# Transformer passes of a small hybrid network: a new order of work on five queues, with t1 in two copies and the layer norm's reciprocal root in the chain of q and k

## The chip, the core and the metric

One core of a Trainium2 chip runs the whole program as one launch. TensorE (PE; PEld is its weight load), VectorE (DVE), ScalarE (ACT), GpSimd (POOL) and SyncE (SP) each work through a queue of their own in order and meet by semaphores. The metric is the device time of one execution in microseconds.

## The reference

The input is x of 2 sequences with 1024 tokens of 128 features. Cut to what matters here:

```python
x = x + 0.5 * L0_ffn(layernorm(x))      # transformer pass a: 6 layers
x = x + L0_attn(layernorm(x))           # gated recurrence over 1024 steps
x = x + 0.5 * L0_ffn(layernorm(x))      # transformer pass b, the same weights
x = x + 0.5 * L1_ffn(layernorm(x))      # experts, 2 of 20
x = x + L1_attn(layernorm(x))           # full attention
x = x + 0.5 * L1_ffn(layernorm(x))

def L0_ffn(x):
    for i in range(6):
        x = attn_layer(shift_tokens(x), ...) + x   # shift_tokens: half of the features one token later
        x = ffn_layer(shift_tokens(x), ...) + x

def attn_layer(x):                      # 16 heads of 64
    q, k, v = split(x @ Wqkv)
    q, k = l2norm(q) * qs, l2norm(k) * ks          # then rotary with a length scale
    sim = (q @ k.T) * 8                 # windows of 32: a token sees its own and the one before
    return softmax(where(mask, -big, sim)) @ v @ Wo

def ffn_layer(x):
    a, gate = split(layernorm(x) @ W1 + b1)
    return a * gelu(gate) @ W2 + b2     # inner width 341
```

## The kernel before

Each transformer pass handles 6 layers x 2 sequences x 8 tiles of 128 tokens, N = 96 tiles in a row. Each engine has its own program (`tensor_program`, `vector_program`, `scalar_program`, `pool_program`), a loop over i in which the order of calls is written out by hand: `new` = i is the tile whose q and k are projected and rotated, `now` = i - 1 the one that is scored, `old` = i - 2 the one whose values are made and whose probabilities are transposed, `last` = i - 3 the one that is attended and added. The feed-forward takes two tiles at once (group g), begun in an even iteration and ended two later.

The steps of a tile, with the lines of the profile:

- `project_q` (L374) and `project_k` (L381): PE, four instructions of 512 columns each into the two banks `qk`, one after the other. ScalarE squares them (L745, L751) into `sq`. VectorE multiplies `qk` by the two rotary tables (`rotate`, L601 into `t1`, L603 into `t2`), sums the squares over each head (L625, L628) and takes the reciprocal roots in 12 small steps (`rsqrt_steps`, L85 to L91, the Newton chain). POOL adds the two products (L908 for q, L912 for k) and scales by the root (L917, L922).
- `turn_q`, `turn_k` (L390, L398): PE transposes q and k into the two banks `sc`, ScalarE copies them out (L758 into `QT`, L767 into `KT` in four copies); POOL's `move_k` (L903) takes the last window of the tile before into `KT`.
- `score` (L407 the mask, L411 64 small products) again into `sc`. VectorE's `largest` takes the maximum (L640) and subtracts it into `probs` (L645), ScalarE takes the exponential (L773), VectorE the row sums (L654) and their reciprocal (L661), POOL multiplies (L929).
- `values` (L432, four products a tile) and `turn_probs` (L444, two) share one bank `vp`; after each of the six ScalarE copies the bank out (L779 into `Vw`, L785 into `PT`) before the next can be written. `attend` (L458) is 64 small products; its result is copied (L791), transposed (L465) and added by VectorE (`residual`, L669).

The feed-forward of a group in two banks `fa`, `fb`: POOL shifts (`shift_rows`, L939, L941), PE transposes (`rows`, L496), VectorE takes mean and variance (L674, L677), copies the variance out (L679), has a Newton chain of its own on two columns, and normalises (L685); PE transposes back (`back`, L502), ScalarE scales (L811), PE makes the gates (L513), ScalarE the gelu (L821), PE the linear half (`lins`, L521), VectorE multiplies (L696), PE contracts (L528), VectorE adds (`finish`, L705).

In iterations 6 to 11 of a layer's 16 the weights of the next layer are made ready: PE's `turn_weights` (L476, two) and `join_weights` (L488, four) go through `vp` at the end of its iteration, ScalarE copies them out (L797, L803), and POOL makes four rotary tables (L877). SP's loads run through the pass, one layer ahead.

`t1` and `t2` hold q and k of one tile (2048 columns): `rotate_q` waits until the q transposes of the tile before are done (`q_turned`), `rotate_k` for the k ones. `probs` is there twice, `sc`, `vp`, `fa` and `fb` once.

Of the kernel before, what the change touches and what calls it, by code (L numbers as in the profile page):

```python
# [309 lines left out]
class TransformerSemaphores:  # L310
    def __init__(self, sem, nm):
# [26 lines left out]
        self.f_var, self.f_newton, self.f_xn, self.f_flipped = (  # L338
            sem(nm + "_f_var"), sem(nm + "_f_newton"), sem(nm + "_f_xn"), sem(nm + "_f_flipped"))
# [17 lines left out]

def tensor_program(pe, c, s, N):
# [6 lines left out]
    t1 = c.t1  # L365
# [18 lines left out]
    def turn_q(n):  # L384
        pe.wait_ge(s.q_scaled, n + 1)
        if n:
            pe.wait_ge(s.centred, 2 * n)
        for half in range(2):
            for k in range(half * HALF, (half + 1) * HALF):
                last = pe.transpose(sc[:, k * P:(k + 1) * P], t1[:, k * P:(k + 1) * P], c.ident[:, :])  # L390
            last.then_inc(s.q_turned, 1)

    def turn_k(n):
        pe.wait_ge(s.k_scaled, n + 1)
        for half in range(2):
            pe.wait_ge(s.qt_ready, 2 * n + half + 1)
            for k in range(half * HALF, (half + 1) * HALF):
                last = pe.transpose(sc[:, k * P:(k + 1) * P], t1[:, INNER + k * P:INNER + (k + 1) * P], c.ident[:, :])  # L398
# [18 lines left out]
    def values(n, w):  # L417
# [73 lines left out]
    def rows(g):  # L491
        pe.wait_ge(s.fx_ready, 2 * g + 2)
        if g:
            pe.wait_ge(s.f_x, g)
        for j in range(GROUP):
            last = pe.transpose(fa[:, j * P:(j + 1) * P], c.fx[:, j * P:(j + 1) * P], c.ident[:, :])  # L496
        last.then_inc(s.f_rows, 1)

    def back(g):
        pe.wait_ge(s.f_xn, GROUP * (g + 1))  # L500
        for j in range(GROUP):
            last = pe.transpose(fa[:, GCOLS + j * P:GCOLS + (j + 1) * P], c.fxn[:, j, :], c.ident[:, :])  # L502
        last.then_inc(s.f_flipped, 1)

    def gates(g):
# [3 lines left out]
        if g:  # L509
            pe.wait_ge(s.f_prod, 3 * g)  # L510
        for i, (at, w) in enumerate(FFC):
            out = (fb[0:w, 0:GCOLS], fb[0:w, GCOLS:], fa[0:w, 0:GCOLS])[i]
# [3 lines left out]
    def lins(g):  # L516
        layer = group_place(g)[0]
        pe.wait_ge(s.f_gelu, 3 * g + 3)
        for i, (at, w) in enumerate(FFC):
            out = (fb[0:w, 0:GCOLS], fb[0:w, GCOLS:], fa[0:w, GCOLS:])[i]  # L520
# [3 lines left out]
    def contract(g):  # L524
        layer = group_place(g)[0]
        pe.wait_ge(s.f_prod, 3 * g + 3)
        for i, (at, w) in enumerate(FFC):
            last = pe.matmul(fa[:, 0:GCOLS], c.W2[layer % 2][0:w, i, :], c.fh[0:w, i, :], start=(i == 0), stop=(i == 2))  # L528
# [7 lines left out]
    for i in range(N + 6):  # L536
# [3 lines left out]
        if new < N:  # L540
            project_q(new)
        if 0 <= now < N:
            turn_q(now)
        if 0 <= last < N:
            attend(last)
        if 0 <= old < N:
            values(old, 0)
        if 0 <= now < N:
            turn_k(now)
        if 0 <= last < N:  # L550
            turn_output(last)
        if 0 <= old < N:
            values(old, 1)
        if even and 0 <= g - 1 < G:
            lins(g - 1)
        if not even and 0 <= g < G:
            back(g)
        if new < N:
            project_k(new)
        if 0 <= old < N:  # L560
            turn_probs(old, 0)
        if 0 <= now < N:
            score(now)
        if 0 <= old < N:
            turn_probs(old, 1)
            values(old, 2)
        if even and 0 <= g - 1 < G:
            contract(g - 1)
        if not even and 0 <= g < G:
            gates(g)  # L570
        if 0 <= old < N:
            values(old, 3)
        if even and 0 <= g < G:
            rows(g)
# [8 lines left out]
def vector_program(dve, c, s, N):  # L583
# [4 lines left out]
    t1, t2, sq = c.t1, c.t2, c.sq  # L588
# [7 lines left out]
    def rotate(i, n, prod):  # L596
# [4 lines left out]
        dve.tensor_tensor(heads(t1[:, part]), heads(qk), table[:, 2 * i, t * DH:(t + 1) * DH].unsqueeze(1).to_broadcast([P, HEADS, DH]),  # L601
                          ALU.mult).then_inc(prod, 1)
        dve.tensor_tensor(t2[:, part].rearrange("p (h a d) -> p h a d", a=2, d=DH // 2), swapped(qk),  # L603
# [3 lines left out]
    def rotate_q(n):  # L607
        dve.wait_ge(s.table, 4 * (tile_place(n)[0] + 1))
        dve.wait_ge(s.q_sq, n + 1)
        if n:  # L610
            dve.wait_ge(s.q_turned, 2 * n)
            dve.wait_ge(s.q_sum, n)
        rotate(0, n, s.q_prod)

    def rotate_k(n):
        dve.wait_ge(s.k_sq, n + 1)
        if n:
            dve.wait_ge(s.k_turned, 2 * n)
            dve.wait_ge(s.k_sum, n)
# [7 lines left out]
    def squares_k(n):  # L627
        dve.tensor_reduce(c.ssq[:, HEADS:], heads(sq[:, INNER:]), AX.X, ALU.add).then_inc(s.k_ssq, 1)  # L628

    def norms(n):  # L630
        dve.wait_ge(s.q_ssq, n + 1)
        dve.wait_ge(s.k_ssq, n + 1)
# [1092 lines left out]
```

## Time and profile before

| | us |
|---|---|
| median of 3 runs | 8010.39 (8007.4 to 8014.43) |
| profiled execution | 8002.75 |
| its span, first to last instruction | 8001.0 |
| first residual addition (L669) of pass a to the last | 120.1 to 2300.4 |
| the same of pass b | 5345.3 to 7527.0 |

Over the span PE is busy 74% of the time, VectorE 74%, ScalarE 39% and POOL 30%; the recurrence between the passes, in which POOL is idle, takes nearly 3000 us of it. Two passes with 96 tiles each can be read as a period: the time between two residual additions of neighbouring tiles. The busy time of an engine over such a stretch says how much of the period it could fill, and the waits and the timeline which instruction released which. Matmul rows of one group are merged in the timeline (x4, x8, x64), and the time stands for the whole group.

### The profile page before, as it was taken

Reading aid. Unit: us, or ns where it says so; the run is one execution under the profiler, and the core shown is the slowest. Engines: PE = TensorE matmul, PEld = TensorE weight load, DVE = VectorE, ACT = ScalarE, POOL = GpSimd, SP = SyncE. Lnnn points to the kernel's source line nnn. Section 1 sums busy time; section 2 is a strip of 40 time slices with the busy share of each in tenths; the row PEclk is TensorE's granted clock in tenths of the full one; section 3 lists DMA queues with packets and bytes.
Section 4 is the critical chain, followed back from the end, with each engine's and each line's share of the span. In section 5 each row is a group of like instructions: output and inputs, shape, how many; then the busy total and the mean of one; then the engine's idle time right before and its main releaser. Section 6 shows DMA issues by size and latency. Waiting matters only on the chain. (4 is left out here: it accounts for less than half of the span.)

```text
span 8001.0 us, 181736 instructions
## 1 busy us (share of the span) xinstructions
PE 5922.6 (74%) x65140; PEld 4101.7 (51%) x65140; DVE 5921.2 (74%) x27619; ACT 3146.3 (39%) x7946; POOL 2435.5 (30%) x2297
## 2 busy tenths in 40 slices
PE   6888888888866666666666666668888888888687
PEld 3444444444446565655656565634444444444444
DVE  5777777777757777777777777767777777777566
ACT  3555555555532222222222222235555555555311
POOL 4555555555510000000000000035555555555200
PEclk9999999999975555555555555579999999999888
DMA  1000000000000000000000000000000000000000
GB/s 41 1 15 12 4 12 4 12 4 1 1 4 2 2 2 2 2 2 2 2 2 2 2 2 2 2 27 1 15 4 12 12 4 12 4 1 2 8 2 12
DMA packets 31493, 50.74 MB, mean 6 GB/s; under 512 B 2191, under 2 KB 24426, under 8 KB 28906
## 3 DMA queue, kind: packets, MB, share of 16 engines
q1 hardware_dynamic: 30158, 38.45, 1.5%
q8 instruction: 526, 8.62, 0.5%
q14 instruction: 397, 3.25, 0.1%
q10 hardware_dynamic: 412, 0.42, 0.0%
HBM read 37.81 MB, written 1.05 MB: 5 GB/s over the span
## 5 line engine op out<-in xcount | busy, mean ns | idle before, releaser
L1157 PE MATMUL g_bank<-hbuf,Wgates 128*128 128x2 f32 x2048 | 601.0, 363 | 1031.1 <-DVE hbuf L1245 977.7
L1157 PEld LDWEIGHTS g_bank<-hbuf,Wgates 128*128 128x128 f32 x2048 | 513.2, 311 | 1146.9 <-DVE hbuf L1245 1092.6
L1265 POOL TENSOR_TENSOR xB<-hbuf,xA 128x32 f32 x64 | 16.4, 256 | 2859.7 <-DVE hbuf L1245 2859.7
L1199 ACT ACTIVATE tg<-g_bank 128x2 f32<-128x2 f32 x1024 | 176.1, 172 | 1697.1 <-PE g_bank L1157 1697.1
L1219 DVE TENSOR_SCALAR sg<-es 128x4 f32<-128x4 f32 x1024 | 173.8, 170 | 554.1 <-ACT es L1201 554.1
L1169 PE MATMUL e_bank<-tg,Weg 128*128 128x2 f32 x2048 | 579.3, 352 | 0.0
L1141 PEld LDWEIGHTS s_bank<-hparts,Wparts 128*128 128x128 bf16 x12288 | 570.7, 117 | 0.0
L1169 PEld LDWEIGHTS e_bank<-tg,Weg 128*128 128x128 f32 x2048 | 515.1, 312 | 0.0
L1141 PE MATMUL s_bank<-hparts,Wparts 128*128 128x2 bf16 x12288 | 469.4, 165 | 0.0
L1236 DVE SCALAR_TENSOR_TENSOR no<-ex,iso,fno 128x1 f32<-128x1 f32 x2048 | 351.1, 212 | 3.7 <-issue 1.6
L1255 DVE SCALAR_TENSOR_TENSOR cn<-ex,sg,fcn 128x1 f32<-128x1 f32 x2048 | 352.1, 214 | 0.0
L912 POOL TENSOR_TENSOR t1b<-t1b,t2b 128x1024 f32<-128x1024 f32 x96 | 226.6, 2360 | 357.1 <-DVE t2b L603 357.1
L912 POOL TENSOR_TENSOR t1a<-t1a,t2a 128x1024 f32<-128x1024 f32 x96 | 226.6, 2360 | 353.5 <-DVE t2a L603 353.5
L917 POOL TENSOR_TENSOR t1b<-t1b,rnormb 128x1024 f32<-128x1024 f32 x96 | 182.5, 1901 | 432.1 <-DVE rnormb L91 432.1
L917 POOL TENSOR_TENSOR t1a<-t1a,rnorma 128x1024 f32<-128x1024 f32 x96 | 182.4, 1900 | 432.1 <-DVE rnorma L91 432.1
L779 ACT COPY Vwa<-banksa 128x512 f32<-128x512 f32 x384 | 224.0, 583 | 225.5 <-PE banksa L432 223.0
L779 ACT COPY Vwb<-banksb 128x512 f32<-128x512 f32 x384 | 224.0, 583 | 224.0 <-PE banksb L432 221.5
L1141 PE MATMUL o_bank<-hparts,Wparts 128*128 128x2 bf16 x6144 | 305.5, 165 | 0.0
L1208 ACT ACTIVATE ex<-e_bank 128x2 f32<-128x2 f32 x1024 | 176.9, 173 | 324.9 <-PE e_bank L1169 324.9
L908 POOL TENSOR_TENSOR t1a<-t1a,t2a 128x1024 f32<-128x1024 f32 x96 | 226.2, 2356 | 233.5 <-DVE t2a L603 229.6
L908 POOL TENSOR_TENSOR t1b<-t1b,t2b 128x1024 f32<-128x1024 f32 x96 | 226.2, 2357 | 233.4 <-DVE t2b L603 229.5
L390 PE MATMUL banksb<-ident,t1b 128*128 128x128 f32 x768 | 122.2, 310 | 219.2 <-POOL t1b L917 219.2
(579 smaller groups left out, 17371.6 us busy)
## 6 DMA issues: line engine op xcount, KB each, us to landing
Wqk0a<-in_L_ffn_Wqkv SPq DMA_DIRECT2D x3, 1024.0 KB
Wva<-in_L_ffn_Wqkv SPq DMA_DIRECT2D x6, 512.0 KB, 6.0
Woa<-in_L_ffn_Wo SPq DMA_DIRECT2D x6, 512.0 KB, 7.3
Wqk1a<-in_L_ffn_Wqkv SPq DMA_DIRECT2D x3, 1024.0 KB
Wqk0b<-in_L_ffn_Wqkv SPq DMA_DIRECT2D x3, 1024.0 KB
Wvb<-in_L_ffn_Wqkv SPq DMA_DIRECT2D x6, 512.0 KB, 6.0
Wob<-in_L_ffn_Wo SPq DMA_DIRECT2D x6, 512.0 KB, 7.2
Wqk1b<-in_L_ffn_Wqkv SPq DMA_DIRECT2D x3, 1024.0 KB
```

The lines of the kernel that those rows point to most:

```text
L779: act.copy(c.Vw[:, NW * (n % 2) + w, :], vp).then_inc(s.v_ready, 1)
L908: pool.tensor_tensor(t1[:, 0:INNER], t1[:, 0:INNER], t2[:, 0:INNER], ALU.add).then_inc(s.q_sum, 1)
L912: pool.tensor_tensor(t1[:, INNER:], t1[:, INNER:], t2[:, INNER:], ALU.add).then_inc(s.k_sum, 1)
L917: pool.tensor_tensor(heads(t1[:, 0:INNER]), heads(t1[:, 0:INNER]), c.rnorm[:, 0:HEADS].unsqueeze(2).to_broadcast([P, HEADS, DH]), ALU.mult ...
L1141: last = pe.matmul(out, Wparts[:, gate, w_part, :], hparts[:, h_part, :], start=False, stop=(w_part, h_part) == LAST_TERM, skip_group_chec ...
L1157: pe.matmul(g_bank[j][:, s * B:(s + 1) * B], Wg[:, 3, 1, :], h, start=False, stop=True, skip_group_check=True).then_inc(g_done, 1)
L1169: pe.matmul(e_bank[j][:, s * B:(s + 1) * B], Weg[:, :], tg[:, :], start=False, stop=True, skip_group_check=True).then_inc(e_done, 1)
L1199: act.activation(tg[:, :], g_bank[j][:, s * B:(s + 1) * B], ACT.Tanh).then_inc(tg_ready, 1)
L1208: act.activation(ex[:, :], e_bank[j][:, s * B:(s + 1) * B], ACT.Exp).then_inc(ex_ready, 1)
L1219: dve.tensor_scalar(sg[:, :, :], es[:, :, :], 1.0, None, ALU.add).then_inc(sg_done, 1)
L1236: last = dve.scalar_tensor_tensor(out=no[:, b:b + 1], in0=ex[:, b:b + 1], scalar=iso[:, b:b + 1], in1=fno[:, b:b + 1], op0=ALU.mult, op1=A ...
L1255: last = dve.scalar_tensor_tensor(out=cn[:, 1, b:b + 1], in0=ex[:, b:b + 1], scalar=sg[:, 0, b:b + 1], in1=fcn[:, 1, b:b + 1], op0=ALU.mul ...
```

## The change

The four programs get a new order of calls, and the semaphores' values follow it. In one iteration, with E for even and O for odd iterations only:

```
PE    project_q(new) values(old,0) turn_output(last) O:gates(g) turn_probs(old,0) project_k(new) turn_q(now)
      turn_probs(old,1) E:rows(g) values(old,1) turn_k(now) E:contract(g-1) values(old,2) values(old,3)
      score(now) attend(old) O:lins(g) E:back(g) weights
DVE   row_sums(old) invert(old) E:multiply(g-1) rotate_q(new) residual(last) squares_q(new) rotate_k(new)
      E:statistics(g) squares_k(new) norms(new) largest(now) E:normalise(g) E:finish(g-1)
ACT   exponent(old) O:scale(g) square_q(new) take_values(old,0) take_probs(old,0) square_k(new) take_q(now)
      take_probs(old,1) take_values(old,1) take_k(now) E:variance(g) take_values(old,2) take_values(old,3)
      O:gelu(g) take_output(old) weights
POOL  norm_probs(old) E:shift_rows(g) add_q(new) shift(new+1) add_k(new) move_k(new) norm_q(new) norm_k(new) tables
```

Exponential, row sums, reciprocal and scaling of the probabilities move from `now` to `old`, one iteration later; `attend` moves from `last` to `old`, one earlier. `t1` is there twice, by the tile's parity. `t2` shrinks to one half, which q and k share: `rotate_k` waits for POOL's `add_q` of its own tile, `rotate_q` for `add_k` of the tile before. The feed-forward's variance goes by ScalarE into two more columns of `ssq`, so that the tile's Newton chain (34 columns) serves it too, and `normalise` reads the root from `rnorm`; its own chain, L679 and 12 steps, is taken out. `rows` and `back` change banks with the linear half and the contraction (`fa` and `fb`). After each gelu ScalarE runs one exponential of a single column. SP's program with all its loads is unchanged. The loop runs to N + 7.

```diff
@@ tensor_program
-                last = pe.transpose(sc[:, k * P:(k + 1) * P], t1[:, k * P:(k + 1) * P], c.ident[:, :])
+                last = pe.transpose(sc[:, k * P:(k + 1) * P], c.t1[n % 2][:, k * P:(k + 1) * P], c.ident[:, :])
...
-        if w == 1 or w == 3:
+        if w == 1:
+            pe.wait_ge(s.pt_ready, 2 * n + 2)
+        if w >= 2:
             pe.wait_ge(s.v_ready, 4 * n + w)
-        if w == 2:
-            pe.wait_ge(s.pt_ready, 2 * n + 2)
...
         if pc == 0:
-            pe.wait_ge(s.v_ready, 4 * n + 2)
+            pe.wait_ge(s.v_ready, 4 * n + 1)
...
     def rows(g):
         pe.wait_ge(s.fx_ready, 2 * g + 2)
         if g:
+            pe.wait_ge(s.f_prod, 3 * g)
...
+    def back(g):
+        pe.wait_ge(s.f_xn, GROUP * (g + 1))
+        if g:
             pe.wait_ge(s.f_x, g)
...
@@ vector_program
     def rotate_q(n):
         dve.wait_ge(s.table, 4 * (tile_place(n)[0] + 1))
         dve.wait_ge(s.q_sq, n + 1)
         if n:
-            dve.wait_ge(s.q_turned, 2 * n)
-            dve.wait_ge(s.q_sum, n)
+            dve.wait_ge(s.k_sum, n)
+        if n >= 2:
+            dve.wait_ge(s.q_turned, 2 * (n - 1))
...
     def rotate_k(n):
         dve.wait_ge(s.k_sq, n + 1)
-        if n:
-            dve.wait_ge(s.k_turned, 2 * n)
-            dve.wait_ge(s.k_sum, n)
+        dve.wait_ge(s.q_sum, n + 1)
+        if n >= 2:
+            dve.wait_ge(s.k_turned, 2 * (n - 1))
...
+    def norms(n, g):
+
+        if n < N:
+            dve.wait_ge(s.q_ssq, n + 1)
+            dve.wait_ge(s.k_ssq, n + 1)
+        if g is not None:
+            dve.wait_ge(s.f_var, g + 1)
         if n:
-            dve.wait_ge(s.q_scaled, n)
-            dve.wait_ge(s.k_scaled, n)
-        rsqrt_steps(dve, s.newton, n * NEWTON, c.ssq[:, :], c.rnorm[:, :], c.ntmp[:, :], 1e-24, 0.0)
+            dve.wait_ge(s.q_scaled, min(n, N))
+            dve.wait_ge(s.k_scaled, min(n, N))
+        rsqrt_steps(dve, s.newton, norm_runs(n, N), c.ssq[:, :], c.rnorm[:, :], c.ntmp[:, :], 1e-24, 0.0)
...
-        dve.wait_ge(s.f_aggr, GROUP * (g + 1))
-        dve.tensor_copy(c.fvar[:, :], c.fmv[:, :, 1]).then_inc(s.f_var, 1)
-        dve.wait_ge(s.f_var, g + 1)
-        rsqrt_steps(dve, s.f_newton, g * NEWTON, c.fvar[:, :], c.frstd[:, :], c.ftmp[:, :], 0.0, 1e-5)
+
+    def normalise(g, n):
+        dve.wait_ge(s.newton, norm_runs(n, N) + NEWTON)
...
@@ scalar_program
+        act.activation(c.scrap[:, :], c.ones[:, 0:1], ACT.Exp).then_inc(s.table_loaded, 1)
+
+    def variance(g, n):
+
+        act.wait_ge(s.f_aggr, GROUP * (g + 1))
+        act.wait_ge(s.newton, norm_runs(n, N))
+        act.activation(c.ssq[:, 2 * HEADS:], c.fmv[:, :, 1], ACT.Identity, bias=c.eps[:, :]).then_inc(s.f_var, 1)
...
@@ pool_program
-        pool.tensor_tensor(t1[:, 0:INNER], t1[:, 0:INNER], t2[:, 0:INNER], ALU.add).then_inc(s.q_sum, 1)
+        t1 = c.t1[n % 2][:, 0:INNER]
+        pool.tensor_tensor(t1, t1, t2[:, :], ALU.add).then_inc(s.q_sum, 1)
...
@@ transformer
-        c.t1, c.t2, c.sq = (sb(x + nm, [P, 2 * INNER]) for x in ("t1", "t2", "sq"))
-        c.ssq, c.rnorm, c.ntmp = (sb(x + nm, [P, 2 * HEADS]) for x in ("ssq", "rnorm", "ntmp"))
+        c.t1 = [sb(f"t1{i}" + nm, [P, 2 * INNER]) for i in range(2)]
+        c.t2, c.sq = sb("t2" + nm, [P, INNER]), sb("sq" + nm, [P, 2 * INNER])
+        c.ssq, c.rnorm, c.ntmp = (sb(x + nm, [P, 2 * HEADS + GROUP]) for x in ("ssq", "rnorm", "ntmp"))
```

## Rows read from the trace of the kernel before

**Rows 1.** one source line: its count, ns shortest/median/longest, first and last start

```profile
L669 DVE TENSOR_TENSOR xB<-banksa,xA x96: 276/283/294, 120.1 to 2300.4; 128x128 f32<-128x128 f32 x96
```

**Rows 2.** busy time by stretch (PE, PEld, DVE, ACT, POOL, clock, DMA, GB/s)

```profile
1200.00:1400.00 200.00, 167.14 (x1857) 98.23 (x1857) 151.24 (x296) 106.58 (x168) 108.36 (x101) 0.95 0.01 4
```

**Rows 3.** waits, 600 to 2200 us: total, times, longest

```profile
POOL t1a L917 <- DVE rnorma L91: 314.6, 69, 5.3
```

**Rows 4.** timeline (start, duration): the feed-forward's Newton, beside POOL and alone

```profile
806.02 1.90 POOL L922 TENSOR_TENSOR t1a<-t1a,rnorma 128x1024 f32<-128x1024 f32 x1
806.22 1.73 DVE L679 COPY fvara<-fmva 128x2 f32<-128x2 f32 x1
813.01 1.22 DVE L601 TENSOR_TENSOR t1a<-banksa,rl0a 128x1024 f32<-128x1024 f32 x1
...
2306.69 0.17 DVE L679 COPY fvara<-fmva 128x2 f32<-128x2 f32 x1
2309.26 0.73 DVE L685 TENSOR_SCALAR fxna<-banksa,fmva,frstda 128x128 f32<-128x128 f32 x2
```

**Rows 5.** timeline: single hand-overs of the chain

```profile
815.41 1.98 PE L381 MATMUL banksa<-Wqk0a,xq1a 128*128 128x512 f32 x4 [1.35 <-DVE t2a L603]
...
883.32 1.88 PE L381 MATMUL banksa<-Wqk0a,xq0a 128*128 128x512 f32 x4
883.52 1.26 DVE L696 SCALAR_TENSOR_TENSOR fha<-banksa,cols,fga 128x256 f32<-128x256 f32 x3 [2.19 <-PE banksa L521]
885.24 1.02 ACT L751 ACTIVATE sqa<-banksa 128x1024 f32<-128x1024 f32 x1 [1.56 <-PE banksa L381]
...
888.58 0.58 ACT L785 COPY PTa<-banksa 128x512 f32<-128x512 f32 x1 [1.83 <-PE banksa L444]
889.31 1.06 PE L432 MATMUL banksa<-Wvo0a,xq2a 128*32 128x512 f32 x8 [0.77 <-ACT PTa L785]
890.30 1.56 PE L528 MATMUL banksa<-fha,W21a 128*128 128x256 f32 x6
...
912.74 1.21 DVE L640 TENSOR_REDUCE mxa<-banksa 128x16 f32<-128x1024 f32 x1
915.31 1.06 ACT L773 ACTIVATE probs0a<-probs0a 128x1024 f32<-128x1024 f32 x1
...
919.18 1.22 DVE L654 TENSOR_REDUCE rsum0a<-probs0a 128x16 f32<-128x1024 f32 x1
920.43 0.25 DVE L661 RECIPROCAL rinv0a<-rsum0a 128x16 f32<-128x16 f32 x1
...
926.62 1.09 PE L398 MATMUL banksa<-ident,t1a 128*128 128x128 f32 x8
927.37 2.39 ACT L767 COPY KT1a<-banksa 64x512 f32<-64x512 f32 x4
...
1012.47 1.16 PE L488 MATMUL banksa<-Woa,WvTa 64*128 64x128 f32 x8 [0.70 <-ACT Vwa L779]
1016.64 1.02 ACT L745 ACTIVATE sqa<-banksa 128x1024 f32<-128x1024 f32 x1
1018.49 0.29 ACT L791 COPY ata<-banksa 128x128 f32<-128x128 f32 x1
...
2273.02 0.59 PE L407 MATMUL banksa<-mask,identb 128*128 128x512 bf16 x2
2275.57 1.23 DVE L640 TENSOR_REDUCE mxa<-banksa 128x16 f32<-128x1024 f32 x1 [1.91 <-PE banksa L411]
```

**Rows 6.** timeline: POOL's addition of k and its two moves

```profile
912.97 2.35 POOL L912 TENSOR_TENSOR t1a<-t1a,t2a 128x1024 f32<-128x1024 f32 x1 [2.55 <-DVE t2a L603]
...
924.94 0.85 POOL L903 COPY KT1a<-KT0a 64x256 f32<-64x256 f32 x2
```

**Rows 7.** a slow k projection in the timeline, and its stretch's granted clock

```profile
676.47 3.41 PE L381 MATMUL banksa<-Wqk1a,xq3a 128*128 128x512 f32 x4 [1.82 <-DVE t2a L603]
...
676.50:679.50 3.00, 3.00 (x4) 1.16 (x5) 1.24 (x2) 0.00 (x0) 2.86 (x3) 0.56 0.02 5
```

More of the change, by code:

```diff
@@ L541, in tensor_program @@
             project_q(new)
+        if 0 <= old < N:
+            values(old, 0)
+        if 0 <= last < N:
+            turn_output(last)
+        if not even and 0 <= g < G:
+            gates(g)
+        if 0 <= old < N:
+            turn_probs(old, 0)
+        if new < N:
+            project_k(new)
         if 0 <= now < N:
             turn_q(now)
-        if 0 <= last < N:
-            attend(last)
         if 0 <= old < N:
-            values(old, 0)
+            turn_probs(old, 1)
+        if even and 0 <= g < G:
+            rows(g)
+        if 0 <= old < N:
+            values(old, 1)
         if 0 <= now < N:
             turn_k(now)
-        if 0 <= last < N:
-            turn_output(last)
+        if even and 0 <= g - 1 < G:
+            contract(g - 1)
         if 0 <= old < N:
[L553 to L561, printed above, removed]
+            values(old, 2)
+            values(old, 3)
         if 0 <= now < N:
@@ L564, in tensor_program @@
         if 0 <= old < N:
[L565 to L568, printed above, removed]
+            attend(old)
         if not even and 0 <= g < G:
-            gates(g)
-        if 0 <= old < N:
-            values(old, 3)
+            lins(g)
         if even and 0 <= g < G:
-            rows(g)
+            back(g)
         if layer + 1 < N // TILES and 6 <= j < 12:
@@ L846, in scalar_program @@
         if new < N:
+            square_q(new)
+        if 0 <= old < N:
+            take_values(old, 0)
+            take_probs(old, 0)
+        if new < N:
             square_k(new)
+        if 0 <= now < N:
+            take_q(now)
         if 0 <= old < N:
-            take_probs(old, 0)
             take_probs(old, 1)
+            take_values(old, 1)
+        if 0 <= now < N:
+            take_k(now)
+        if even and 0 <= g < G:
+            variance(g, new)
+        if 0 <= old < N:
             take_values(old, 2)
-        if 0 <= now < N:
-            exponent(now)
+            take_values(old, 3)
+        if not even and 0 <= g < G:
+            gelu(g)
         if 0 <= old < N:
-            take_values(old, 3)
+            take_output(old)
         if layer + 1 < N // TILES and 6 <= j < 12:
@@ L860, in scalar_program @@
                 keep_weights(layer + 1, j - 8)
-        if not even and 0 <= g < G:
-            gelu(g)
 def pool_program(pool, c, s, N):
-    t1, t2 = c.t1, c.t2
+    t2 = c.t2
     def heads(a):
@@ L955, in pool_program @@
         layer, j = divmod(i, TILES)
-        if 0 <= now < N:
-            move_k(now)
+        if 0 <= old < N:
+            norm_probs(old)
+        if even and 0 <= g < G:
+            shift_rows(g)
         if new < N:
             add_q(new)
-        if even and 0 <= g < G:
-            shift_rows(g)
         if new + 1 < N:
```

117 lines of the change are left out of this document (56 added, 61 removed).

## The prediction

> **What bounds the kernel now.** I read first the residual additions of one transformer pass, one per tile of 128 tokens: 96 of them from 120.1 to 2300.4 us, so 22.95 us a tile and 45.9 us a pair of tiles [rows 1]. The second pass runs the same code. The two passes are some 4400 of 8001 us; nothing else changes. Then the busy times of a stretch: in 200 us PE is busy 167, VectorE 151, ScalarE 107, POOL 108 [rows 2]. No engine is full, so a pair's time is a chain through all of them. The totals of the waits name it: POOL's first scaling waited 69 times, 314.6 us, for the last Newton step of VectorE [rows 3]. The chain is rotate q, project k, square, rotate k, maximum, Newton, POOL's scaling, transpose of q, and only then rotate q of the next tile, because t1 exists once. In every second iteration (the even ones) the feed-forward's own Newton chain lies on VectorE before that next rotate q as well: from 806.22 to 813.01 us, 6.8 us with its normalisation, while the same instructions take 3.3 us (2306.69 to 2309.26, and 0.73) at the pass's end, where POOL is idle [rows 4].
>
> **What goes.** t1 twice ends the wait of rotate q for the transposes. The feed-forward's 13 small VectorE instructions go, their two columns ride in the other Newton chain, and ScalarE gets one small instruction: VectorE loses 6 us a pair. The probabilities' sum, reciprocal and scaling move one iteration later. That is 3 us a tile less on the old chain, but the new one is not shorter by this: it has to be walked.
>
> **The new chain, odd iteration.** Zero is the start of rotate q, and each step names who releases it [rows 5]. PE's k projection waits for both products: 2.40 (813.01 to 815.41). To ScalarE's square 1.92 (883.32 to 885.24): 4.32. The square and the two copies of q behind it, to the next ScalarE instruction, 1.85 (1016.64 to 1018.49): 6.17. That is the second copy of probabilities, for which PE's second values product waits; 0.73 (888.58 to 889.31): 6.90. Product 0.99 (889.31 to 890.30), then the transposes of k: 7.89; their first half to ScalarE 0.75 (926.62 to 927.37): 8.64. Four copies of k, 2.39: 11.03. The third values copy lies behind them on ScalarE, and the fourth product waits for it: 0.73, then 0.99 to the scores: 12.75. Scores to maximum 2.55 (2273.02 to 2275.57): 15.30. Maximum and subtraction to exponential 2.57 (912.74 to 915.31): 17.87. Exponential 1.06 and a hand-over: 18.95. Row sums, which now stand at the head of VectorE's queue with the reciprocal and rotate q behind them, 1.25 (919.18 to 920.43): 20.20; the reciprocal 0.25 and the feed-forward's multiply, up to 1.26: 21.6, its last instruction being issued behind 0.1 earlier. PE's side comes out level: behind the scores (about 2.4) the attend of 64 small products, as many and as small as the scores' (2.55 less 0.59 for the mask), 1.9, the linear half 1.5 (its twin at 890.30), q's projection to its square 1.92, square 1.02, also 21.6. So 21.6 to rotate q of the even iteration.
>
> **Even iteration.** The same up to the transposes of k at 7.89 and their end at 8.8. The contraction (890.30, 1.5 without its drain) stands before the third values product: 10.3; copy right behind its 1.06 (889.31): 11.45, fourth product 12.2, scores 13.2, maximum 15.7. Normalisation follows the subtraction at 18.2 and takes 0.73: 18.9. PE's two transposes back wait for that with the next q projection queued behind them: 19.2, square at 21.15, rotate q at 22.2. The probabilities' side would be ready at 20.8, so here the added wait of PE sets the end. VectorE's rotate k waits for POOL's addition of q (t2 is one half now), which stands behind the shift of rows, at 5.9 instead of 5.4; it does not matter, since squares and Newton end before 15.7. A pair: 21.6 + 22.2 = 43.8 against 45.9.
>
> **Weights.** In 6 of 16 tiles of five layers ScalarE's weight copy now stands before the next exponential. PE starts those products behind the linear half or the transposes back, 1.16 long [rows 5], and the copy is another 0.58 (as 888.58's). The exponential starts at 18.5 + 1.2 + 0.6 = 20.3 and not 17.9, in an even iteration at 21.1 and not 18.3, where 1.0 of it was slack: 2.4 and 1.4 later, the two transposing ones 0.5 less. Some 10 us a layer, 50 a pass. In the old order this copy stands before the gelu and is already in the mean of 45.9. Its POOL tables stay at the end of the queue and reach the next scaling in time.
>
> **Newton beside POOL.** In the old order POOL waits while this chain runs. Now the addition of k, 2.35 long, and two moves of k, together 0.85, lie beside it [rows 6]. What that can cost is in [rows 4]: the copy of 0.17 us takes 1.73 and ends at 807.95, with POOL's instruction of 806.02, 1.90 long. The whole chain and its normalisation took 6.8 and not 3.3. Without the normalisation's 0.73 that is 2.6 and 6.1, and Newton costs between these. I take 3.2, near the lower end, because after the addition only two short moves can come between its steps: POOL's next scaling waits for Newton itself. Odd, it starts when the addition ends, at 10.2, and is over by 13.5; even, it waits for ScalarE's variance behind the copies of k, 11.3, and is over by 14.5. Both lie before the maximum, 15.3 and 15.7. So it costs the path nothing at 3.2, with 1.2 of cover in the even iteration; at 6.1 the even iteration ends 1.7 later.
> The Trainium skill (SBUF — State Buffer, "Who interferes with whom") says that a VectorE instruction in a two-port mode, or with two SBUF inputs, and a POOL instruction exclude each other for a whole instruction. The trace agrees for the copy. By that rule every step of the chain can wait, the products of y and t too, and it speaks against the new place; what that comes to at most is rival 3.
>
> **TensorE's clock.** It is 0.95 granted in the mean [rows 2]. After a wait of 1.82 the k projection took 3.41 us, at a granted 0.56 in that stretch, so nearly all of it at the lower level of 1.2 GHz; after 1.35 it took 1.98 [rows 5, 7]. PE's long wait for POOL disappears, but PE is now on the chain. In the walk PE stands 1.9 before the fourth values product (odd), 0.6 and 1.3 around the first four transposes (even), and 1.4 and 1.8 there after a weight copy. Each fall costs 1.4 (3.41 less 1.98). I take it for the 12 to 15 worst weight iterations, 18 us a pass, and one in ten of the others, 13; the bounds are 0 and about 85.
>
> **Sum.** A pass: 48 x 43.8 + 50 + 31 = 2183, against 96 x 22.95 = 2203: 20 less, in two passes 40. Start and end of a pass change by a few us at most. The profiled execution took 8002.75 (span 8001.0), so 7963; the median of the runs is 7.6 higher, so 7970.
>
> **Rivals.**
> 1. The clock never falls: 51 less a pass, 102 in all, 7908. For it: the waits are split by products, and after 1.35 it held. Against: 1.9 at one place, and 0.6 and 1.3 together, come to what it fell after.
> 2. The other side: it falls in each even iteration. 48 x 1.4 + 18 = 85 in place of 31: 34 more a pass, 8078. It decides where the waits of 0.6 and 1.3 add up like the one of 1.82 and not like the one of 1.35. For it: these waits come at the same place in each pair.
> 3. Newton loses to POOL as the feed-forward's chain did: 1.7 in each even iteration, 82 a pass on top of the forecast, 8133. Against: POOL has nothing to do but two moves.
> 4. It doesn't do what it says: one wait is exchanged for another of the same size, some 0.4 a pair that the walk has missed, 8010. For it: the walk's gain is only 2.1 of 45.9.
>
> **How the numbers follow.** Forecast 0.46, rivals 0.16, 0.15, 0.06 and 0.17 in order. A measurement can tell about 0.2%, 16 us, from no change, and the bound for faster is 7994. The forecast's own spread, 0.4 us a pair or 40 in all, puts three quarters of it below 7994, a fifth within and little above. Faster: 0.35 + 0.16 = 0.51, some 0.52. Same: 0.09 + 0.12 = 0.21. Slower: 0.27. The range takes rival 2 in and most of rival 1's side: 7885 to 8085.
>
> **What would show it.** Right: residual additions 22.6 to 22.8 apart, a wait of rotate q for ScalarE's square and not for transposes, the fourth values product waiting for ScalarE behind the copies of k, Newton beside POOL over before the scores are, exponentials late after weight copies. Wrong: Newton's last step followed at once by the maximum, k projections of 3 us in most pairs, or a pair below 43.5.

## The result: 0.6% slower, and the profile after

The changed kernel takes 8056.24 us (median; 8047.26 to 8066.69) against 8009.6 of the kernel before on the same chip: a ratio of 1.0058 with a 95% interval of 1.0040 to 1.0075. The forecast was 7970 (7885 to 8085). The time is inside the range, but on the wrong side: it lies between the forecast and rival 2. The profiled execution took 8055.14, its span is 8052.9.

The residual additions of the kernel after (a source line: count, ns shortest, median and longest, first and last start), which answer to [rows 1]:

```profile
L678 DVE TENSOR_TENSOR xB<-banksa,xA x96: 275/280/291, 119.2 to 2328.7; 128x128 f32<-128x128 f32 x96
L678 DVE TENSOR_TENSOR xB<-banksb,xA x96: 275/280/291, 5365.6 to 7581.8; 128x128 f32<-128x128 f32 x96
```

Pass a takes 2209.5 us from the first addition to the last where it took 2180.3, pass b 2216.2 where it took 2181.7 (5345.3 to 7527.0). That is +29.2 and +34.5; outside the passes the span is 11.8 shorter, and the sum is the 51.9 between the two spans. The forecast had -20 for each pass, and additions 22.6 to 22.8 apart; they are 23.3.

Busy times of the same 200 us as in [rows 2], after (PE, PEld, DVE, ACT, POOL, clock, DMA, GB/s):

```profile
1200.00:1400.00 200.00, 157.04 (x1729) 89.60 (x1729) 135.79 (x249) 109.36 (x178) 106.78 (x97) 0.98 0.01 4
```

VectorE has lost 15 of 151 us here, and 160 of 1223 in the longer stretch from 600 to 2200: some 4 us a pair, where the prediction had 6. The feed-forward's chain (201 us of that stretch) is gone, but the tile's own chain grew from 157 to 212. The granted clock of these 200 us is higher than before. Both go the way that was wanted; neither is the time. The waits of a stretch of pass a, after (engine, line, releaser: us in total, times, longest):

```profile
ACT sqa L762 <- PE banksa L385: 175.3, 68, 4.8
...
PE banksa L436 <- ACT Vwa L790: 89.6, 68, 1.8
POOL t10a L939 <- issue: 85.7, 34, 2.7
...
PE banksa L436 <- ACT PTa L796: 80.6, 68, 1.4
...
PE banksa L508 <- DVE xA L713: 72.3, 34, 2.5
...
PE banksa L385 <- DVE t2a L607: 64.3, 64, 1.7
...
DVE t11a L605 <- ACT sqa L756: 58.8, 34, 2.7
...
POOL t11a L939 <- issue: 46.5, 35, 1.3
```

The wait of [rows 3], POOL's first scaling (now L939) for Newton, has shrunk from 314.6 us to 132.2. It is listed as "issue" here, but the scaling starts 0.13 us behind Newton's last step (886.07 and 886.20, 909.00 and 909.13). The wait of rotate q (L605) for transposes is gone. Rotate q of the odd tiles, which ends the even iteration, waits for ScalarE's square of q (L756); that of the even tiles follows VectorE's own queue. The fourth values product (L436) waits for ScalarE behind the copies of k, as the walk had it. One row was in no step of the walk: PE's transposes back (L508) wait 2.1 us in every even iteration for `finish` (L713), VectorE's last addition of the group before.

### The profile page after: what moved, and what is told of

It reads as the page before. It is cut to its first block and busy times, and to the rows that moved or that the text cites. A ratio compares the mean times of both kernels' runs of the same rounds, so it can differ in the third digit from the quotient of the medians.

```text
span 8052.9 us, 181012 instructions
## 1 busy us (share of the span) xinstructions
PE 5837.5 (72%) x65140; PEld 4016.0 (50%) x65140; DVE 5538.3 (69%) x26419; ACT 3194.4 (40%) x8144; POOL 2454.3 (30%) x2301
## 3 DMA queue, kind: packets, MB, share of 16 engines
HBM read 37.81 MB, written 1.05 MB: 5 GB/s over the span
## 5 line engine op out<-in xcount | busy, mean ns | idle before, releaser
L1168 PEld LDWEIGHTS o_bank<-hparts,Wparts 128*128 128x128 bf16 x6144 | 243.0, 104 | 0.0
L649 DVE TENSOR_REDUCE mxb<-banksb 128x16 f32<-128x1024 f32 x96 | 117.6, 1225 | 178.5 <-PE banksb L415 178.5
L649 DVE TENSOR_REDUCE mxa<-banksa 128x16 f32<-128x1024 f32 x96 | 117.6, 1225 | 177.3 <-PE banksa L415 177.3
L1228 ACT ACTIVATE es<-s_bank 128x4 f32<-128x4 f32 x1024 | 178.2, 174 | 150.1
L762 ACT ACTIVATE sqb<-banksb 128x1024 f32<-128x1024 f32 x96 | 98.5, 1026 | 263.9 <-PE banksb L385 263.9
L762 ACT ACTIVATE sqa<-banksa 128x1024 f32<-128x1024 f32 x96 | 98.5, 1026 | 257.5 <-PE banksa L385 257.5
L1272 DVE TENSOR_TENSOR hbuf<-cn,rn 128x2 f32<-128x2 f32 x1024 | 166.8, 163 | 34.8
```

The costliest lines, as they stand in the source:

```text
L649: dve.tensor_reduce(c.mx[:, :], sc.rearrange("p (h j) -> p h j", j=KEYS), AX.X, ALU.max).then_inc(s.max_done, 1)
L762: act.activation(c.sq[:, INNER:], qk, ACT.Square).then_inc(s.k_sq, 1)
L1168: last = pe.matmul(out, Wparts[:, gate, w_part, :], hparts[:, h_part, :], start=False, stop=(w_part, h_part) == LAST_TERM, skip_group_chec ...
L1228: act.activation(es[:, :, :].rearrange("p g b -> p (g b)"), s_bank[j][:, s * 2 * B:(s + 1) * 2 * B], ACT.Exp, scale=-1.0).then_inc(es_read ...
```

## Reading the new period

For all kernels here the intervals between neighbouring residual additions were sorted into even and odd iterations, with and without weight work. Means in us; "lower" is the time of a pass that TensorE's granted clock stood at its lower level, 1.2 GHz; where passes a and b differ, both stand.

| kernel | us | ratio to before | pass a / b | even, no weights | odd, no weights | even, weights | odd, weights | lower |
|---|---|---|---|---|---|---|---|---|
| before | 8010 | | 2180 / 2182 | 27.3 | 18.6 / 18.7 | 27.9 | 19.2 | 225 |
| after | 8056 | 1.0058 (1.0040 to 1.0075) | 2210 / 2216 | 23.5 / 23.8 | 21.8 | 26.4 | 23.7 | 157 / 171 |
| finish_first | 7948 | 0.9931 (0.9915 to 0.9948) | 2162 / 2161 | 22.8 | 21.8 | 24.8 | 23.7 | 82 |
| weights_later | 7958 | 0.9942 (0.9925 to 0.9959) | 2168 / 2173 | 23.2 / 23.6 | 21.8 | 25.5 / 25.2 | 22.5 | 89 / 113 |
| pe_kept_busy | 7934 | 0.9912 (0.9895 to 0.9928) | 2155 / 2153 | 22.9 | 21.8 | 24.0 | 23.7 | 10 / 7 |
| finish_and_weights | 7879 | 0.9845 (0.9829 to 0.9862) | 2125 / 2122 | 22.8 / 22.5 | 21.8 | 23.7 / 24.1 | 22.5 | 34 / 27 |
| all_three | 7854 | 0.9817 (0.9800 to 0.9833) | 2113 / 2113 | 22.45 | 21.8 | 23.4 | 22.5 | 3 |

The kernel before that ran beside each of these had a median between 8002 and 8010, so differences in us to after, below, are good to some 8.

The median of the even iterations without weights, pass a, is 22.92 after (23.6 in pass b), and of the odd ones 21.76; the walk had 22.2 and 21.6. Here is that even iteration, from rotate q of an even tile (894.54) to the next (917.42), 22.88 later; timeline of after (start, duration, engine, line; in brackets the idle time before and its releaser):

```profile
894.54 1.21 DVE L605 TENSOR_TENSOR t10a<-banksa,rl0a 128x1024 f32<-128x1024 f32 x1
...
910.42 1.23 DVE L649 TENSOR_REDUCE mxa<-banksa 128x16 f32<-128x1024 f32 x1 [1.42 <-PE banksa L415]
...
911.68 1.29 DVE L654 TENSOR_TENSOR probs1a<-banksa,mxa 128x512 f32<-128x512 f32 x2
...
912.88 0.72 DVE L693 TENSOR_SCALAR fxna<-banksa,fmva,rnorma 128x128 f32<-128x128 f32 x2
...
913.52 0.47 DVE L713 SCALAR_TENSOR_TENSOR xA<-banksa,cols,xB 128x256 f32<-128x256 f32 x1
...
914.14 0.41 PE L508 MATMUL banksa<-ident,fxna 128*128 128x128 f32 x2 [2.12 <-DVE xA L713]
...
914.39 1.88 PE L378 MATMUL banksa<-Wqk0a,xq1a 128*128 128x512 f32 x4
...
916.31 1.02 ACT L756 ACTIVATE sqa<-banksa 128x1024 f32<-128x1024 f32 x1 [1.15 <-PE banksa L378]
...
917.42 1.22 DVE L605 TENSOR_TENSOR t11a<-banksa,rl0a 128x1024 f32<-128x1024 f32 x1 [1.82 <-ACT sqa L756]
```

Maximum 15.9 after the start (walk: 15.7), normalisation 18.3 (18.2). Then, where the walk lets PE go on at 19.2, `finish` stands in between: `back(g)` waits for the normalised tile *and* for `f_x`, which `finish` of the group before raises. In VectorE's new order `finish` is called behind `normalise`. PE starts at 19.6.

## Experiments on the three suspects

Three theories stood for what the walk had missed. First: `finish` behind `normalise` costs the even iteration its 0.47. Second: the weight copies ahead of the exponential cost what the walk said, some 45 to 50 us a pass. Third: TensorE's clock falls more often than I took it to, as in rival 2. One kernel for each, then their combinations.

**finish_first**: the addition goes ahead of the Newton chain.

```diff
@@ vector_program, the loop
             squares_k(new)
+        if even and 0 <= g - 1 < G:
+            finish(g - 1)
         if new < N or even and 0 <= g < G:
...
             normalise(g, new)
-        if even and 0 <= g - 1 < G:
-            finish(g - 1)
```

> The changed kernel with one call moved on VectorE: finish(g-1), the feed-forward's last addition, stands before the Newton chain and no longer behind the normalisation. Theory: the transposes back wait for that addition too (f_x), so the even iteration is 0.6 us longer than the walk had it; 96 pairs of tiles x 0.64 = 61 us less, about 7995 us, the tile pair 44.7 to 44.1. Rival, that another lane (row sums, reciprocal) is ready only at the same time: no change, 8056.

Measured 7948.16: 108 us less than after, where the theory had 61. The median even iteration went from 22.92 to 22.43. Its timeline, an iteration from 835.10 to 857.52:

```profile
845.57 0.48 DVE L713 SCALAR_TENSOR_TENSOR xA<-banksa,cols,xB 128x256 f32<-128x256 f32 x1 [0.40 <-PE banksa L532]
...
853.44 0.72 DVE L693 TENSOR_SCALAR fxna<-banksa,fmva,rnorma 128x128 f32<-128x128 f32 x2
...
854.22 0.44 PE L508 MATMUL banksa<-ident,fxna 128*128 128x128 f32 x2 [1.63 <-DVE fxna L693]
```

PE's wait is 1.63 and not 2.12, and the normalised tile ends it. The term itself is right, 0.49 x 47 = 23 us a pass. But a pass gained 47 and 55. The rest is in the weight iterations (26.4 to 24.8) and in the time at the lower clock, halved from 157 and 171 to 82: with less of a wait the clock falls less often. I had not expected that a half microsecond would do so much.

**weights_later**: ScalarE copies the weights one iteration later, behind the exponential; PE's order stays.

```diff
@@ scalar_program, the loop
-        layer, j = divmod(i, TILES)
+        layer, j = divmod(i - 1, TILES)
         if 0 <= old < N:
             exponent(old)
+        if 0 <= layer < N // TILES - 1 and 6 <= j < 12:
+            if j < 8:
+                take_weights(layer + 1, j - 6)
+            else:
+                keep_weights(layer + 1, j - 8)
...
-        if layer + 1 < N // TILES and 6 <= j < 12:
...
```

> The changed kernel with ScalarE's copies of the next layer's joined weights behind the exponential of the next iteration and not before it. Theory: the copy in front delays exponential, row sums and rotate q by some 2.3 us where an even iteration follows, of which PE's own 1.2 us of weight products would remain; 30 places x 1.0 = 30 us less, about 8025. Rival, PE's weight products and the next q projection behind them decide alone: no change, 8056. A second rival, the fall of TensorE's clock is what makes these iterations long: no change of the excess, 8056.

Measured 7958.26, 98 less, three times what was expected. The odd weight iterations fell from 23.67 to 22.54, which is the copy's own price there; the even ones from 26.4 to 25.5 and 25.2. Of the 42 us a pass, 17 are the odd iterations (15 x 1.13). The rest I read as the clock's again: 89 and 113 us at the lower level.

**pe_kept_busy**: TensorE transposes the identity into a bank that nobody reads at that time, 8 times ahead of the even k projection and 10 times ahead of the transposes back. The results are unused. Nothing else changes.

```diff
@@ tensor_program
+    def idle(place, times):
+        for _ in range(times):
+            pe.transpose(place[:, 0:P], c.ident[:, :], c.ident[:, :])
...
             turn_probs(old, 0)
+        if even and 0 < now < N:
+            pe.wait_ge(s.centred, 2 * now)
+            idle(sc, 8)
         if new < N:
             project_k(new)
...
             lins(g)
+        if even and 0 <= old < N:
+            idle(vp, 10)
         if even and 0 <= g < G:
             back(g)
```

> The changed kernel with extra transposes of the identity on PE in even iterations, 8 before the k projection and 10 behind the attend, into banks that nobody reads then; their result is not used. Theory: the 28 to 35 stretches a pass at the lower granted clock, most of them around the weight iterations, cost 1.4 to 1.8 us each; without them 80 to 110 us less, 7945 to 7975, and a granted clock of 1.0 in the passes. Rival, the clock costs nothing because the slow products lie off the chain: 8056 or a little more, as the extra products stand in PE's queue (0.9 and 1.1 us each).

Measured 7934.11, 122 less than after, the most of the three and some 10 beyond the expected 7945 to 7975. Nothing waits for these instructions' results. First two slow projections in the timeline of after, both in weight iterations, and the granted clock of the second:

```profile
1006.63 0.41 PE L508 MATMUL banksa<-ident,fxna 128*128 128x128 f32 x2 [2.12 <-DVE xA L713]
...
1006.97 1.40 PE L492 MATMUL banksa<-Woa,WvTa 64*128 64x128 f32 x8
...
1008.30 3.38 PE L378 MATMUL banksa<-Wqk0a,xq1a 128*128 128x512 f32 x4
...
1039.13 3.78 PE L385 MATMUL banksa<-Wqk0a,xq2a 128*128 128x512 f32 x4 [1.58 <-DVE t2a L607]
```

```profile
1039.20:1042.20 3.00, 3.00 (x4) 1.34 (x5) 1.20 (x2) 0.00 (x0) 2.72 (x3) 0.50 0.01 3
```

A q projection of 3.38 and a k projection of 3.78, where 914.39 took 1.88; the granted clock is 0.50, all of it at 1.2 GHz. In pe_kept_busy, the stretch from 892 us and the clock of 1600 us of pass a:

```profile
892.50 1.31 PE L383 MATMUL banksa<-ident 128*128 128x128 f32 x10
...
894.67 0.41 PE L512 MATMUL banksa<-ident,fxna 128*128 128x128 f32 x2 [0.86 <-DVE xA L722]
...
894.92 1.88 PE L378 MATMUL banksa<-Wqk0a,xq1a 128*128 128x512 f32 x4
```

```profile
600.00:2200.00 1600.00, 1324.62 (x15205) 794.03 (x15205) 1091.83 (x2033) 878.88 (x1422) 876.62 (x788) 1.00 0.02 6
```

The same stretch of after:

```profile
600.00:2200.00 1600.00, 1266.97 (x14303) 730.02 (x14302) 1063.09 (x1978) 861.17 (x1392) 854.86 (x766) 0.97 0.02 6
```

From 0.97 to 1.00, and the passes are 54.5 and 63.0 us shorter. The median even iteration without weights stays at 22.89, so the extra transposes shorten nothing but the falls. That is the price of the clock in the changed kernel, net of what the transposes cost; the forecast took 31.

**finish_and_weights**: the first two edits together, no extra transposes. (The weights' copies stand an iteration later in ScalarE's queue, as in weights_later; the expectation says earlier.)

> The changed kernel with two of the three edits together: the group's last addition ahead of the normalisation, and the weights' copies an iteration earlier in ScalarE's queue; PE gets no extra transposes. If the falls of TensorE's clock are made by the waits that the two edits shorten, the falls go with them: the two gains of a pass add up (47 + 42 and 55 + 43 us), the passes take some 2120 us, the time is 8056 - 187 = 7869 (7855 to 7885), and the stretches at the lower level come to under 40 us a pass. Rival: the falls come from PE standing idle in every pair, whichever step it waits for; then the 80 to 110 us a pass at the lower level that each edit alone left stay, worth some 30 us a pass over the version that also has the transposes: 7854 + 60 = 7915 (7900 to 7935).

Measured 7879.39 (expected 7869, the rival 7915). The passes take 2125 and 2122, with 34 and 27 us at the lower level. So most falls were not there because PE idles somewhere in each pair; they were made by these waits, and go with them.

**all_three**: both edits and the extra transposes (8 in each place).

> The three edits together, with 8 extra transposes at both places. If the three causes add up: 8056 - 61 - 30 - 90 = 7875 us, faster than the kernel before by 1.7%. If they are the same wait seen three times: about 7960.

Measured 7854.39 (expected 7875), some 2.4% less than after and 1.8% less than before: of all kernels here the fastest. A pass takes 2113, the even iteration without weights 22.45, the odd one 21.77.

## Experiments on the steps that held

**own_newton** gives the feed-forward its own Newton chain back, between the subtraction and the normalisation; everything else is as after. The instruction of ScalarE for the variance is left out.

```diff
@@ vector_program, normalise
-        dve.wait_ge(s.newton, norm_runs(n, N) + NEWTON)
+        dve.wait_ge(s.f_aggr, GROUP * (g + 1))
+        dve.tensor_copy(c.fvar[:, :], c.fmv[:, :, 1]).then_inc(s.f_var, 1)
+        dve.wait_ge(s.f_var, g + 1)
+        rsqrt_steps(dve, s.f_newton, g * NEWTON, c.fvar[:, :], c.frstd[:, :], c.ftmp[:, :], 0.0, 1e-5)
...
```

> The changed kernel with the feed-forward's own Newton chain put back, between maximum and normalisation (copy of the variance and 12 steps); ScalarE's variance instruction is left out. Theory: POOL's scalings lie beside it, so it costs 4 to 6 us an even iteration, all of it in front of the transposes back and so on the chain: 380 to 580 us more, 8440 to 8640. Rival: without POOL in the way 2.6 us, of which 1 is covered: 8200.

Measured 8451.45, a ratio of 1.0561 (1.0540 to 1.0582). Timeline of own_newton:

```profile
928.98 0.16 DVE L691 COPY fvara<-fmva 128x2 f32<-128x2 f32 x1
...
931.54 0.73 DVE L697 TENSOR_SCALAR fxna<-banksa,fmva,frstda 128x128 f32<-128x128 f32 x2
...
932.81 0.66 PE L509 MATMUL banksa<-ident,fxna 128*128 128x128 f32 x2 [4.69 <-DVE xA L717]
```

The chain is 2.56 long with POOL idle: POOL's scalings ended at 927.84. PE waits 4.69 in front of its transposes back, 2.57 more than after, and the time at the lower level rises to 403 us a pass. The even iterations without weights are 4.7 longer in the mean; 2.6 of this is the chain, and the rest I read as the clock's. So the expected time came out by luck: the theory had POOL's scalings beside the chain, but its length is the rival's 2.6, all of it on PE's path, and the clock made up the rest. Of the parts that were taken out of the change one at a time, sharing one chain is worth the most, 395 us; without it the new order would be far slower than the old one.

**moves_last**: POOL's two moves of k come behind its scalings and no longer beside Newton.

```diff
@@ pool_program, the loop
-            move_k(new)
-        if new < N:
             norm_q(new)
             norm_k(new)
+            move_k(new)
```

> The changed kernel with POOL's move of k behind the two scalings, so that only the addition of k lies beside the Newton chain. Theory: Newton beside POOL is covered by the wait for the scores, so nothing changes, 8056 within 16 us. Rival: the chain sets the maximum's start, and 0.4 to 0.8 us an iteration come back, 75 to 150 us less.

Measured 8063.97, 1.0079 (1.0063 to 1.0096): no difference from after. Newton beside POOL in after, an odd iteration:

```profile
880.76 2.37 POOL L933 TENSOR_TENSOR t11a<-t11a,t2a 128x1024 f32<-128x1024 f32 x1 [2.62 <-DVE t2a L607]
...
881.83 1.34 DVE L85 TENSOR_SCALAR ssqa<-ssqa 128x34 f32<-128x34 f32 x1
...
884.02 0.85 POOL L922 COPY KT1a<-KT0a 64x256 f32<-64x256 f32 x2 [0.90 <-ACT KT0a L778]
884.10 0.37 DVE L91 SCALAR_TENSOR_TENSOR rnorma<-ntmpa,rnorma 128x34 f32<-128x34 f32 x1
884.50 0.42 DVE L89 TENSOR_TENSOR ntmpa<-rnorma 128x34 f32<-128x34 f32 x1
...
885.87 0.20 DVE L91 SCALAR_TENSOR_TENSOR rnorma<-ntmpa,rnorma 128x34 f32<-128x34 f32 x1
...
888.34 1.23 DVE L649 TENSOR_REDUCE mxa<-banksa 128x16 f32<-128x1024 f32 x1 [2.27 <-PE banksa L415]
```

The first step, L85, ends with POOL's addition (883.17 and 883.13); two of the later steps take 0.4 beside POOL's moves where such a step takes 0.20 alone. The chain is over at 886.07, 2.3 before the maximum. The Trainium skill (SBUF — State Buffer, "Who interferes with whom") says that a VectorE instruction with two SBUF inputs contends with a POOL instruction that reads SBUF; these two rows agree, and together they cost some 0.4 here.

**no_early_table**: without the exponential of one column behind the gelu.

```diff
@@ scalar_program, the gelu
-        act.activation(c.scrap[:, :], c.ones[:, 0:1], ACT.Exp).then_inc(s.table_loaded, 1)
```

> The changed kernel without the exponential of one column that ScalarE runs after each gelu. If that small instruction takes the change of function off the exponential of the next tile, which then stands on the chain of the even iteration (maximum, subtraction, exponential, row sums), each pair takes 1.0 to 1.3 us more: 2 x 48 x 1.15 = 110, so 8165 (8140 to 8185). Rival: PE's side (the wait for the normalised tile and q's projection) ends the even iteration and hides up to some 1 us of it: 8056 to 8080.

Measured 8146.27, 1.0174 (1.0154 to 1.0195): 90 us more, the theory at its lower edge. Timeline of no_early_table, in the order of time:

```profile
883.12 3.47 PE L378 MATMUL banksa<-Wqk0a,xq3a 128*128 128x512 f32 x4
...
903.30 1.22 DVE L649 TENSOR_REDUCE mxa<-banksa 128x16 f32<-128x1024 f32 x1 [2.27 <-PE banksa L415]
...
904.98 0.27 ACT L802 COPY ata<-banksa 128x128 f32<-128x128 f32 x1 [1.09 <-PE banksa L462]
905.27 1.28 ACT L784 ACT_TABLE_LOAD   x1
...
906.56 1.06 ACT L784 ACTIVATE probs0a<-probs0a 128x1024 f32<-128x1024 f32 x1
...
1050.77 0.58 ACT L814 COPY Wvo1a<-banksa 128x512 f32<-128x512 f32 x1 [2.28 <-PE banksa L492]
1051.37 1.28 ACT L784 ACT_TABLE_LOAD   x1
...
1052.67 1.06 ACT L784 ACTIVATE probs0a<-probs0a 128x1024 f32<-128x1024 f32 x1
```

Maximum to exponential is 3.26, against 2.58 in after (888.34 to 890.92): 0.68, and the odd iterations without weights are 22.43 in place of 21.76, just that. In the odd iterations with weights the load stands between the weights' copy (L814) and the exponential: from copy to exponential 1.90 (1050.77 to 1052.67) against 0.48 in after (1032.63 to 1033.11), 1.42 more, and these iterations rose by 1.41, from 23.67 to 25.08. 30 x 0.67 + 15 x 1.41 = 41 us a pass, of the 53 and 43 that the passes grew. So most of the price is the table's: less than the expected 1.0 to 1.3 in a plain pair, more where weights are copied. The mean even iteration without weights rose too, by 0.6 in pass a and 0.2 in pass b, though no instruction of it changed; 883.12 shows a q projection of 3.47 there. That rest I read as the clock's, which was not tried apart. (The Trainium skill, ScalarE: Activation LUTs, "What ACT_TABLE_LOAD costs", gives 1.28 for the load, which agrees, and a drain of 1.38 beside it; here the load starts 0.02 behind the copy that ends at 905.25, so the measured rows have no drain.)

## Experiments on the kernel before

**before_t1_twice**: the kernel before with `t1` in two copies and the waits that go with it, alone.

> The kernel before with t1 in two copies alone, old order, t2 as it was. Theory: in the old order the wait of rotate q for the transposes is followed by another: PE's k projection stands in PE's queue behind transposes, attend and values, so little comes of it, 7985 to 8003. Rival: the single t1 was the bound of the odd iteration, 1.3 us a pair less, 7880.

Measured 8002.1, 0.9999 (0.9989 to 1.0008): nothing. One row of the waits of before, 600 to 2200 us (total, times, longest):

```profile
DVE t1a L601 <- PE banksa L390: 42.3, 23, 2.2
```

This wait of rotate q for the transposes of q has no row in before_t1_twice, and the time is the same. So the single t1, with which the prediction closes the chain of the old order, did not bound it by itself; in the old order the copies buy no time without the rest of the reordering.

**before_kept_busy**: 14 extra transposes in every iteration and 8 more in the odd ones, in the old order. Here `idle` writes into `vp`, once ScalarE has copied that bank out.

```diff
@@ tensor_program, the loop
             project_q(new)
+        if 0 <= old < N:
+            idle(old, 14)
...
+        if not even and 0 <= g < G:
+            if g:
+                pe.wait_ge(s.f_prod, 3 * g)
+            for _ in range(8):
+                pe.transpose(fb[:, 0:P], c.ident[:, :], c.ident[:, :])
```

> The kernel before with extra transposes of the identity on PE, 14 behind each q projection and 8 more in odd iterations before the transposes back, where PE waits for POOL and VectorE; their result is not used. Theory: the 63 stretches a pass at the lower clock cost the old order less than the new one, since PE is off its chain: 0.85 us a pair of tiles (17.8 against 19.5 in every second odd iteration), 80 us in all, about 7925, and so the changed order without falls (7934) is no better than the old one without falls. Rival: they cost nothing in the old order, 8003, and the new order is better by 70 us once the clock holds.

Measured 8006.1, 1.0003 (0.9993 to 1.0012): the theory's 7925 failed. The time at the lower level fell from 225 to 99 and 106 us a pass, and the k projection of [rows 7] is fast after the same wait; timeline of before_kept_busy:

```profile
679.43 1.98 PE L392 MATMUL banksa<-Wqk1a,xq3a 128*128 128x512 f32 x4 [1.82 <-DVE t2a L621]
```

1.98 and not 3.41, yet the pass is as long as before: the odd iterations without weights fell from 18.63 to 18.24 in pass a and from 18.72 to 18.22 in pass b, those with weights grew from 19.2 to 19.9 and 20.1.

**before_kept_plain**: the same, without the 14 transposes in iterations with weight work.

> The kernel before with the 14 extra transposes of TensorE ahead of the transposes of q in all iterations but those with weight work, and the 8 of the odd iterations as in before_kept_busy. There the odd intervals without weight work fell from 18.63 to 18.24 us in the mean, some 33 of a pass, 13 us, and the intervals with weight work grew by as much; without the transposes in these the growth should go and the 13 us stay: 2 x 13 = 26, so 7977 (7965 to 7990). Rival: in the old order a fall costs nothing that lasts, because the next tile gives it back, and the growth elsewhere was that giving back: 8003 (7995 to 8010).

Measured 7973.83, 0.9954 (0.9938 to 0.9971), against an expected 7977; the rival, that a fall costs the old order nothing, is out. The passes gained 13 and 18 us while the time at the lower level fell by 113 and 123. In the changed kernel 147 and 164 us less brought 54 and 63. So a microsecond at the lower level cost the new order 0.37 to 0.38 and the old one 0.12 to 0.15, net of what the extra transposes cost. I read this as falls that lie mostly beside the chain in the old order and more often on it in the new one; where each of them lies was not followed.

## Why the prediction was wrong

**The walk of the even iteration left out a wait; this is the step that failed first.** It says "PE's two transposes back wait for that with the next q projection queued behind them: 19.2", "that" being the normalisation. In the diff `back` has two waits, and the second, `f_x`, stands right beside the first. The walk follows `f_xn` alone; `f_x` is raised by `finish`, which stands behind the normalisation in VectorE's new order. Measured: 0.49 of the 0.7 that the even iteration is longer than the walk (22.92 against 22.2), as finish_first shows. The remaining 0.2 lies in hand-overs behind it: square to rotate q 1.11 in place of 1.05, transposes back to square 2.17 in place of 1.95. With the addition ahead of Newton, so that the wait is as the walk has it (finish_first), a pass takes 2162 and 2161: 18 and 20 less than before, where the forecast had 20 less.

**The clock term was half of what it is.** 31 us a pass predicted, 54.5 and 63.0 measured. The size of one fall held: after's q and k projections lose 1.5 and 1.8, for the 1.4 taken. The number failed. By the intervals the weight iterations lose some 35 us a pass (15 x 2.3 in the even ones) where I had 18, the others 19 and 27 (30 x 0.6 and 0.9) where I had 13. The walk counted PE's waits at the values and the transposes of k; the slow projections sit elsewhere, on the k projection (one after a wait of 1.58) and on the q projection behind the transposes back, where the missed wait of 2.12 is. Of 192 each in the two passes, 46 k projections and 38 q projections of after took over 2.4 us; in finish_first it is 38 and 14. So the first failure made part of the second.

**What held.** The odd iteration: 21.76 for 21.6, with VectorE's queue and PE's side level, as the walk had it. The weights: without clock falls (pe_kept_busy) they cost 1.1 in an even and 1.9 in an odd iteration, 15 of each: 45 a pass for 50. The exponential of a weight iteration starts 20.3 after rotate q (1012.83 to 1033.11), as worked out, behind the copy (L814):

```profile
1012.83 1.23 DVE L605 TENSOR_TENSOR t11a<-banksa,rl0a 128x1024 f32<-128x1024 f32 x1 [1.34 <-ACT sqa L756]
...
1032.63 0.58 ACT L814 COPY Wvo1a<-banksa 128x512 f32<-128x512 f32 x1 [1.97 <-PE banksa L492]
...
1033.11 1.06 ACT L784 ACTIVATE probs0a<-probs0a 128x1024 f32<-128x1024 f32 x1
```

Newton beside POOL is over before the maximum in both iterations (886.07 and 888.34 in an odd one, 909.00 and 910.42 in the even one above), so rival 3 falls. Start and end of a pass, "a few us at most", were more: the last three intervals of after are 19.5, 19.3 and 15.7 us where a steady run would have 67 together (two odd ones of 21.8 and an even one of 23.5), some 13 less; in the old order the short end is in the mean of 22.95 already.

**The sum again**, against the forecast of 7963 for the profiled execution: even iterations 0.7 x 47 x 2 = 66, odd 0.16 x 47 x 2 = 15, clock 23 + 32 = 55, weights -10, ends of the passes some -23 (13 less at each end, about 1 more at each start), outside -12: 91, of the 92 that are missing (8055.14 less 7963).

**Of the rivals**, 2 has the mechanism, split waits that make the clock fall, though not in each even iteration and not at the places it names. Rival 4, "one wait is exchanged for another of the same size, some 0.4 a pair that the walk has missed", describes the missed wait to a tenth of a microsecond; together they make the loss. I gave the two 0.32. With both queue positions put right and the clock held (all_three) the pass takes 2113, 67 and 69 less than before, and without the extra transposes (finish_and_weights) 2125 and 2122. So the order of the new walk is a good one; the change lost its gain to two queue positions and the clock falls that came with them.

**One thing was not seen at all**: the old order's mean of 45.9 a pair contains clock falls of its own and weight work that mostly hides. Its pair without either is 27.36 + 17.81 = 45.17 (medians of before_kept_plain), the new one's 22.89 + 21.76 = 44.65 (of pe_kept_busy). The new order's real lead was 0.5 a pair, 24 us a pass; the weights and falls that it puts on its chain cost more than that.

## What to carry to other kernels

Read every wait of a moved instruction off the diff and place the releaser in its own engine's new order; two waits on one instruction are two walks. When a chain is moved onto PE, price the clock by whether a slow projection lies on the new chain, and not by how much slow time the trace shows; extra transposes into a free bank are a cheap experiment that tells this, and here also a cheap cure. Here it paid to put work that comes only in some iterations (the weights' copies) behind the instruction on the chain, and not ahead of it.

## What the chip showed that was not expected

- A wait shortened by 0.49 us halved the time at the lower clock (157 and 171 us a pass to 82) and gave back twice its own size: 47 and 55 us a pass, where the wait itself is 23. Taken out together, the two small delays gave 85 and 94 us a pass, a little less than their single gains added up (89 and 98).
- Extra work on TensorE made the program faster: 18 more transposes in a pair, ten of them 1.31 us of PE's time, brought 122 us in the new order. In the old order they brought 35 us or nothing, by where they stood.
- Time at the lower clock is no measure of loss: before had the most of it (225 us a pass), and taking half away gave 13 and 18 us; after had 157 and 171, and taking nearly all away gave 54 and 63.
